# Loading ScalarE's tables by one-column activations, and another order of two halves' units behind a recurrence

## The chip, the cores and the metric

The kernel runs as one program on the 8 cores of one Trainium2 chip. Each core takes 4 of the 32 batch rows (256 tokens), and no core speaks to another. The metric is the device time in microseconds (us) of the slowest core.

## The reference

The input is x of 32 x 64 x 128 and a context of the same shape, in float32. Eight layers follow each other, each on a layer norm of x and added to x. `_layernorm` subtracts the mean and divides by a square root.

```python
x = x + L0_xattn(norm(x), ctx)   # 16-head attention
x = x + L0_ffn(norm(x))          # low rank, gelu
x = x + L1_xattn(norm(x), ctx)   # LSTM over 64 steps, each step attends to the context
x = x + L1_ffn(norm(x))          # mixture of 8 experts and a shared one, silu
x = x + L2_xattn(norm(x), ctx)   # mLSTM: exp, log of a sigmoid, then a norm per head
x = x + L2_ffn(norm(x))          # quantised linear, convolution over 3, silu, quantised linear
x = x + L3_xattn(ctx, norm(x))   # attention at 5 sampled places per head (16 heads)
x = x + L3_ffn(norm(x))          # mixture of experts, top 2 of 8
```

## The kernel before

Everything lies in SBUF with the 128 channels on the partitions and tokens in the free dimension. The LSTM of layer 3 is a chain of 64 steps that goes through TensorE, ScalarE and VectorE several times a step. The other layers are cut into units and put beside it. Layers up to 2 run for the first quarter of the time steps ahead of the recurrence (norms 1 and 2 stand there) and for the rest within it.

Layers 4 to 7 are cut into two halves by time, half 0 (c = 0) and half 1 (c = 1). Their stages are norm4, mix4 (mixture), norm5, lstm5 (the mLSTM), heads5 (the norm per head), norm6, ffn6, norm7, and then the sampled attention, d7. Half 0's stages run inside the second half of the recurrence, in thirds of a step, by `units_beside`. Its last pieces (the hidden layer's quantising in ffn6, its transposes `hq`, the `out` projection, and norm7) and its d7 are left over when the recurrence ends. Half 1 can begin only then. Behind both halves come d7 of half 1, norm8 and the last mixture, m8.

Behind the recurrence every engine issues the two halves side by side. `side_by_side` always takes the work whose next unit has the lowest slot, and the first work, half 0, on a tie. Half 1's unit n has slot 3n (`beside_slot`). Half 1's units are counted in `units_alone`: norm4 1 and 2, mix4 from 3 to 14, norm5 15 and 16, lstm5 17 to 24 (abs 18, run 19, rows and scan 20, picks and exps 21 to 23, the last sums 24), heads5 25 and 26, norm6 27 and 28, ffn6 29 to 37 (quantising 29, turn 30, up 31, mids and convolution 32 and 33, tanh and silu 34, h transposes 35, hq 36, out 37), norm7 38 and 39. Half 0's rest has the slots of the table `AFTER`: 0 and 1 are quantising, 2 is `hq`, 3 is `out`, 4, 5 and 8 are norm7's centre, variance and spread. Its d7 has slot 5 x unit + 15 (`sampled_slot`). The units of d7 are 0 (query), 1 and 3 (offsets and their transposes), 4 to 8 and 10 to 14 (ten chunks; in each a spread matmul L1870, an Abs on ScalarE L1976 called a hat, a clamp on VectorE L1939 also called a hat, and a sample on TensorE L1855), 9 and 15 (the last sample of each half of the heads, and the scores, L1916 to L1921), 16 (weighting of the values, L1927 to L1932), 17 and 18 (transpose L1884 and projection L1886), 19 (the add to x). The copy of sampled values (L1966) belongs to units 11 and 15, the Exp (L1969) to 12 and 15, the first weighting to 13.

Each engine takes its instructions in the order in which the program issued them. ScalarE's functions need tables: the program writes none of the loads, they are put in ahead of the activation that needs a function which the loaded table lacks. One table holds Exp and Tanh, another Exp and Ln, another Sqrt; Square, Copy, Abs and Identity run without a load of their own in the profile.

Half 1's norms are `ln_tensor`, `ln_scalar` and `ln_vector`: a matmul that subtracts the mean, a Square (L172), a matmul that averages (L164), a Sqrt (L174), a reciprocal (L177) and a product (L182). Half 0's norms avoid the Sqrt: GpSimd finds the inverse root by Newton steps (L234 to L239) and two matmuls (L209) spread it.

`l_fill(n)` issues n matmuls (L811) whose result nobody reads.

## Time and profile before

| | us |
|---|---|
| median of 3 runs | 502.69 (501.71 to 504.16) |
| the profiled execution | 502.26 |
| its span on the slowest core, core 2 | 500.7 |
| spans of the eight cores | 495.5 to 500.7 |
| TensorE matmul busy | 389.4 (78%) |
| VectorE busy | 276.6 (55%) |
| ScalarE busy | 165.4 (33%) |
| GpSimd busy | 57.5 (11%) |

The profile was taken on the slowest core. Times in its rows are us from the start of the span, then the duration. The recurrence ends at about 343 us. Idle time before an instruction stands in brackets, with the engine that ended it. Some 1.6 us of the execution lie outside the span. The busy shares are means over stages with different limits, so the rows below are taken stage by stage.

### The profile page before, as it was taken

Reading aid. Unit: us, or ns where it says so; the run is one execution under the profiler, and the core shown is the slowest. Engines: PE = TensorE matmul, PEld = TensorE weight load, DVE = VectorE, ACT = ScalarE, POOL = GpSimd, SP = SyncE. Lnnn points to the kernel's source line nnn. Section 1 sums busy time; section 2 is a strip of 40 time slices with the busy share of each in tenths; the row PEclk is TensorE's granted clock in tenths of the full one; section 3 lists DMA queues with packets and bytes.
Section 4 is the critical chain, followed back from the end, with each engine's and each line's share of the span. In section 5 each row is a group of like instructions: output and inputs, shape, how many; then the busy total and the mean of one; then the engine's idle time right before and its main releaser. Section 6 shows DMA issues by size and latency. Waiting matters only on the chain.

```text
span 500.7 us, 18271 instructions; the slowest of 8 cores (495.5 to 500.7 us)
## 1 busy us (share of the span) xinstructions
PE 389.4 (78%) x7780; PEld 261.7 (52%) x7780; DVE 276.6 (55%) x1066; ACT 165.4 (33%) x587; POOL 57.5 (11%) x183
## 2 busy tenths in 40 slices
PE   3476988787788888789989988886797865674797
PEld 2464455544545444566656544443686643452475
DVE  1321555656575566657755565665264456355754
ACT  2026253322434332323332233343215234352211
POOL 1540013322110001340012002000100000000000
PEclk9695599977899997979996679996578555977999
DMA  8200243342320000000000000000000000000000
GB/s 223 72 4 1 83 113 91 100 109 72 105 79 3 3 3 2 3 3 3 3 4 1 3 3 3 1 3 2 2 0 3 0 3 0 1 3 0 2 0 12
DMA packets 3825, 14.04 MB, mean 28 GB/s; under 512 B 544, under 2 KB 672, under 8 KB 3488
## 3 DMA queue, kind: packets, MB, share of 16 engines
q1 hardware_dynamic: 3744, 12.87, 9.1%
q8 instruction: 62, 1.02, 0.8%
q14 instruction: 19, 0.16, 0.1%
HBM read 12.73 MB, written 0.13 MB: 26 GB/s over the span
## 4 chain that ended last, share of the span: by engine, by line
PE 46%; DVE 27%; ACT 16%; issue 9%; DMA 2%; POOL 1%; POOLq 0%; SPq 0%; DVEq 0%
PE ps L817 5%; PE ps L811 4%; PE ps L828 4%; ACT l_p L882 4%; PE ps L848 4%; DVE l_uv L862 3%; DVE l_pt L871 3%; ACT l_tt L878 3%; PE ps L293 2%; DVE l_ct L864 2%; ACT l_tc L880 2%; DVE l_nmax L869 2%; DVE l_tt L863 2%; DVE l_hm L867 2%; DMA pack_attn<-in_attn 2%
## 5 line engine op out<-in xcount | busy, mean ns | idle before, releaser
L811 PE MATMUL ps<-l_fill 128*128 128x384 bf16 x222 | 55.9, 369 | 1.2 <-ACT ln_r L174 0.8
L828 PE MATMUL ps<-l_cq,l_hm 128*4 128x64 f32 x512 | 20.2, 234 | 24.2 <-DVE l_hm L867 24.0
L882 ACT ACTIVATE l_p<-ps,l_nmax 128x65 f32<-128x65 f32 x64 | 20.3, 317 | 53.4 <-DVE l_nmax L869 53.2
L862 DVE SCALAR_TENSOR_TENSOR l_uv<-l_tt 128x64 f32<-128x64 f32 x64 | 16.4, 256 | 35.8 <-ACT l_tt L878 35.7
L878 ACT ACTIVATE l_tt<-ps 128x96 f32<-128x96 f32 x64 | 16.1, 251 | 46.9 <-PE ps L817 46.2
L885 ACT ACTIVATE l_y<-ps,l_rcp 128x32 f32<-128x32 f32 x64 | 18.4, 288 | 39.6 <-PE ps L848 38.0
L817 PE MATMUL ps<-pack_lstm,l_attn 128*4 128x128 f32 x504 | 28.0, 298 | 2.8 <-DVE l_attn L874 1.4
L803 PE MATMUL ps<-pack_lstm,xn 128*4 128x128 f32 x512 | 29.2, 306 | 1.2 <-DVE xn L182 1.2
L811 PEld LDWEIGHTS ps<-l_fill 128*128 128x128 bf16 x222 | 20.0, 107 | 19.1 <-issue 11.0
L833 PE MATMUL ps<-pack_lstm,l_hm 128*32 128x128 f32 x512 | 29.2, 301 | 0.0
L870 DVE TENSOR_TENSOR l_ch<-l_cw,ps 128x256 f32<-128x256 f32 x64 | 27.0, 422 | 2.9 <-PE ps L833 2.8
L880 ACT ACTIVATE l_tc<-l_ct 128x4 f32<-128x4 f32 x64 | 13.2, 206 | 46.4 <-DVE l_ct L864 46.4
L838 PE MATMUL ps<-pack_lstm,l_hm 128*4 128x128 f32 x504 | 28.4, 299 | 0.0
L869 DVE TENSOR_REDUCE l_nmax<-ps 128x1 f32<-128x65 f32 x64 | 14.4, 225 | 23.5 <-PE ps L828 22.9
L874 DVE STREAM_TRANSPOSE l_attn<-l_y 128x32 f32<-128x32 f32 x64 | 13.5, 212 | 22.0 <-ACT l_y L885 21.4
L828 PEld LDWEIGHTS ps<-l_cq,l_hm 128*4 128x4 f32 x512 | 7.0, 84 | 34.1 <-DVE l_hm L867 33.2
L177 DVE RECIPROCAL ln_r<-ln_r 128x124 f32<-128x124 f32 (+3 forms) x9 | 9.3, 1031 | 28.1 <-ACT ln_r L174 28.1
L234 POOL TENSOR_SCALAR lnc_y<-lnc_v 64x2 int32<-64x2 int32 (+3 forms) x9 | 1.7, 187 | 199.5 <-DVE lnc_v L223 199.5
L848 PE MATMUL ps<-l_ch,l_pt 128*4 128x32 f32 x1024 | 20.2, 199 | 4.9 <-DVE l_pt L871 0.3
L841 PE MATMUL ps<-l_sum,pack_lstm 128*4 128x1 f32 x512 | 13.6, 165 | 12.2 <-ACT l_p L882 12.0
L841 PEld LDWEIGHTS ps<-l_sum,pack_lstm 128*4 128x4 f32 x512 | 7.2, 85 | 28.9 <-ACT l_p L882 26.8
L1976 ACT ACTIVATE shared<-ps,pack_mid 128x512 f32<-128x512 f32 x20 | 13.4, 686 | 13.5 <-PE ps L1870 13.3
(397 smaller groups left out, 867.0 us busy)
## 6 DMA issues: line engine op xcount, KB each, us to landing
pack_moe<-in_moe SPq DMA_DIRECT2D x16, 433.0 KB, 3.6
pack_lstm<-in_lstm SPq DMA_DIRECT2D x1, 1634.5 KB, 14.3
pack_attn<-in_attn SPq DMA_DIRECT2D x1, 1048.5 KB, 8.9
pack_mid<-in_mid SPq DMA_DIRECT2D x2, 485.5 KB, 3.5
pack_mid<-in_mid SPq DMA_DIRECT2D x2, 485.0 KB, 3.6
pack_first<-in_first SPq DMA_DIRECT2D x1, 448.0 KB, 4.0
pack_ffn<-in_ffn SPq DMA_DIRECT2D x1, 402.5 KB, 10.1
out_x<-pack_first SPq DMA_DIRECT2D x1, 128.0 KB, 1.9
```

The source lines that it names most:

```text
L803: nc.tensor.matmul(g[32 * j:32 * j + B], xn[:, t:TOK:T], w_x[:, j, :], start=True, stop=False)
L811: nc.tensor.matmul(ps[:, SC, 128:128 + FILL], l_fill16[:, 0:128], l_fill16[:, 0:FILL], start=True, stop=True)
L817: mm = nc.tensor.matmul(g[32 * j:32 * j + B], l_attn[:, t - 1, 0:B], w_a[:, j, :], start=False, stop=True)
L828: mm = nc.tensor.matmul(score[32 * j:32 * j + B, 0:T], l_hm[:, cut(j, B)], l_cq[:, cut(j, T)], start=False, stop=True)
L833: mm = nc.tensor.matmul(hpart[t % 2][32 * b:32 * b + 32], l_h[:, b:b + 1].broadcast_to([128, 32]), v["wout_h"], start=True, stop=True)
L838: nc.tensor.matmul(g[32 * j:32 * j + B], l_h, w_h[:, j, :], start=False, stop=False)
L848: mm = nc.tensor.matmul(ctxt[t % 2][32 * j:32 * j + B], l_pt[:, 32 * k:32 * k + B], l_ch[:, k, cut(j, 32)], start=k == 0, stop=k == 1)
L862: nc.vector.scalar_tensor_tensor(l_uv[:, :, :], l_tt[:, 0:2, :], 1.0, l_tt[:, 2:5:2, :], ALU.add, ALU.mult).wait_op(l_tanh_ready, t + 1, G ...
L869: nc.vector.tensor_reduce(l_nmax[:, :], score, AX.X, ALU.max, negate=True).wait_op(l_scored, t + 1, GE).then_inc(l_max_ready, 1)
L870: nc.vector.tensor_tensor(l_ch[:, :, :], l_cw[:, :, :], spread(hpart[t % 2], 1, 2), ALU.add).wait_op(l_hp_ready, t + 1, GE).then_inc(l_ch_ ...
L878: nc.scalar.activation(l_tt[:, 0:3, :].rearrange("p a b -> p (a b)"), gates_of(t)[:, 0:96], ACT.Tanh, scale=0.5).wait_op(l_gates_ready, t ...
L882: nc.scalar.activation(l_p[:, :], score, ACT.Exp, bias=l_nmax[:, :], accum_out=l_sum[:, :]).wait_op(l_max_ready, t + 1, GE).then_inc(l_exp ...
```

## The change

A helper, `table`, issues an activation of one column with a given function, whose result nobody reads; the load of that function's table is then put ahead of it. `ln_scalar` calls it ahead of its Square unless `early` is given. For half 1's norm4, norm5 and norm6 `early` is given; a call stands where half 1's work begins (Sqrt), behind mix4's last Tanh (Sqrt), behind norm5 (Exp) and behind norm6 (Exp).

The second edit gives half 0's left-over units other slots. The third takes eight fills with their waits away from ffn6's h transposes, moves two waits to the hq transposes, and puts four fills behind norm4's averaging matmul.

```diff
+        table_of = sb("table_of", [128, 16])
+        tables = itertools.count()
+
+        def table(function):
+            at = next(tables)
+            nc.scalar.activation(table_of[:, at:at + 1], eps_ln[:, :], function)
+
+        def ln_scalar(act, h, n, cols, eps, early=False):
             yield h
+            if not early:
+                table(ACT.Sqrt)
             nc.scalar.activation(ln_q[:, 0:cols], ps[:, LNB, 0:cols], ACT.Square)...
             yield h + 1
             nc.scalar.activation(ln_r[:, 0:cols], ps[:, LNB, 256:256 + cols], ACT.Sqrt, bias=eps[:, :])...
...
                 yield u["h", k]
                 if k == 0:
-                    if c == 1:
-                        pe.wait_ge(d7_scored, 2)
-                        pe.wait_ge(d7_v_copied, 2)
-                        pe.wait_ge(b6_u_ready, FB * (c + 1))
-                        l_fill(4)
-                        pe.wait_ge(b6_conv, FB * (c + 1))
-                        l_fill(4)
                     pe.wait_ge(b6_silu, c + 1)
...
                 yield u["hq", k]
                 if k == 0:
                     if c == 1:
+                        pe.wait_ge(d7_scored, 2)
+                        pe.wait_ge(d7_v_copied, 2)
                         l_fill(7)
...
                     yield from ln_tensor(pe, u[stage]["at"], ln_index(c, which), src, cols, *weights, alone=which == 4)
+                    if which == 0:
+                        l_fill(4)
...
-                return ln_scalar(act, u[stage]["at"], ln_index(c, which), cols, eps)
+                return ln_scalar(act, u[stage]["at"], ln_index(c, which), cols, eps, early=which in (0, 1, 3))
+            if c == 1:
+                table(ACT.Sqrt)
             yield from norm("norm4", 0, na, eps_ln)
             if c == 0:
                 yield from ms_scalar(act, u["mix4"])
             else:
                 yield from mx_scalar(act, u["mix4"]["at"], c)
+                table(ACT.Sqrt)
             yield from norm("norm5", 1, na, eps_ln)
+            if c == 1:
+                table(ACT.Exp)
             yield from l5_scalar(act, u["lstm5"], c)
             yield from norm("heads5", 2, na, eps_head)
             yield from norm("norm6", 3, na, eps_ln)
+            if c == 1:
+                table(ACT.Exp)
             yield from b6_scalar(act, u["ffn6"], c)
             yield from norm("norm7", 4, NB, eps_ln)
...
         def sampled_slot(unit):
-            return 5 * (unit - SAMPLED) + 15
+            return 5 * (unit - SAMPLED) + 20
...
-        AFTER = {0: 1, 1: 2, 2: 4, 3: 7, 4: 8, 5: 10, 8: 13}
+        AFTER = {0: 1, 1: 2, 2: 7, 3: 8, 4: 10, 5: 11, 8: 17}
```

## Rows read from the trace of the kernel before

**Rows 1.** The page: the chain that ended last, shares by engine

```profile
PE 46%; DVE 27%; ACT 16%; issue 9%; DMA 2%; POOL 1%; POOLq 0%; SPq 0%; DVEq 0%
```

**Rows 2.** Grouped lines, ScalarE: count, busy us and mean ns, idle us before

```profile
L174 ACT ACT_TABLE_LOAD x7 | 9.0, 1283 | 0.1
```

**Rows 3.** Timeline (start, us, what, idle before), ScalarE, heads5 and norm6

```profile
405.25 0.27 ACT L172 ACTIVATE ln_q<-ps 128x124 f32<-128x124 f32 x1 [2.01 <-PE ps L160]
405.55 1.28 ACT L174 ACT_TABLE_LOAD   x1
406.84 0.36 ACT L174 ACTIVATE ln_r<-ps,eps_head 128x124 f32<-128x124 f32 x1
...
409.81 0.27 ACT L172 ACTIVATE ln_q<-ps 128x124 f32<-128x124 f32 x1 [2.03 <-PE ps L160]
410.97 0.36 ACT L174 ACTIVATE ln_r<-ps,eps_ln 128x124 f32<-128x124 f32 x1 [0.88 <-PE ps L164]
```

**Rows 4.** Timeline, ScalarE and TensorE, norm 2

```profile
47.71 0.31 ACT L174 ACTIVATE ln_r<-ps,eps_ln 128x64 f32<-128x64 f32 x1
...
46.45 0.69 PE L164 MATMUL ps<-ln_q,pack_first 128*128 128x64 f32 x2 [0.31 <-ACT ln_q L172]
```

**Rows 5.** Timeline, TensorE, behind the recurrence

```profile
345.43 1.09 PE L1691 MATMUL ps<-pack_first,b_hq 128*128 128x128 f32 x4 [0.53 <-DVE b_hq L1645]
...
347.28 2.05 PE L1697 MATMUL ps<-b_hqt,pack_mid 128*128 128x128 f32 x8 [0.35 <-ACT b_hqt L1739]
...
357.02 1.08 PE L209 MATMUL ps<-pack_first,lnc_y 64*128 64x64 f32 x4 [2.10 <-POOL lnc_y L239]
...
361.00 1.22 PE L976 MATMUL ps<-mx_xn,pack_moe 128*128 128x124 f32 x4
```

**Rows 6.** Timeline, ScalarE, norm4

```profile
348.45 0.36 ACT L174 ACTIVATE ln_r<-ps,eps_ln 128x124 f32<-128x124 f32 x1
```

**Rows 7.** Timeline, ScalarE and TensorE, norm5 and lstm5

```profile
383.20 0.36 ACT L174 ACTIVATE ln_r<-ps,eps_ln 128x124 f32<-128x124 f32 x1
...
381.94 0.48 PE L164 MATMUL ps<-ln_q,pack_first 128*128 128x124 f32 x2 [0.36 <-ACT ln_q L172]
...
388.05 0.60 PE L1477 MATMUL ps<-l_logf,pack_mid 128*128 128x8 f32 x2 [0.16 <-DVE l_logf L1522]
```

**Rows 8.** Timeline, TensorE, the second value sum of lstm5

```profile
400.79 0.66 PE L1855 MATMUL ps<-d_kvb,shared 128*32 128x32 f32 x32 [1.29 <-DVE shared L1939]
```

**Rows 9.** Timeline, VectorE, half 0's first weighting and half 1's quantising

```profile
409.12 0.21 DVE L1927 TENSOR_REDUCE d_sum<-d_sc 128x8 f32<-128x40 f32 x1
...
410.37 0.70 DVE L1932 TENSOR_REDUCE d_ctok<-shared 128x64 f32<-128x320 f32 x1
...
413.41 0.42 DVE L1635 TENSOR_REDUCE b_amax<-ps 62x2 f32<-62x256 f32 x1 [0.46 <-PE ps L1656]
```

**Rows 10.** Timeline, VectorE and TensorE, ffn6 of half 1

```profile
415.52 0.48 DVE L1916 TENSOR_TENSOR shared<-ps,d_qt 128x320 f32<-128x320 f32 x1
...
418.30 2.04 PE L1668 MATMUL ps<-b_xqt,pack_mid 128*128 128x124 f32 x8 [2.11 <-ACT b_xqt L1727]
...
423.15 2.77 PE L811 MATMUL ps<-l_fill 128*128 128x384 bf16 x8
425.71 0.98 PE L1681 MATMUL ps<-pack_first,b_h 128*128 128x128 f32 x4
```

**Rows 11.** Timeline, TensorE, ffn6's hq transposes and out projection; ScalarE, d7_first

```profile
429.46 0.63 PE L1691 MATMUL ps<-pack_first,b_hq 128*128 128x128 f32 x4 [1.62 <-DVE b_hq L1645]
430.85 1.13 PE L1697 MATMUL ps<-b_hqt,pack_mid 128*128 128x128 f32 x8 [0.77 <-ACT b_hqt L1739]
...
436.22 0.20 ACT L1960 ACTIVATE d_first<-eps_ln 128x1 f32<-128x1 f32 x1
```

**Rows 12.** Stretches: busy us (and count) of PE, PEld, DVE, ACT, POOL; granted clock; DMA

```profile
368.00:370.00 2.00, 2.00 (x15) 1.75 (x14) 1.55 (x6) 0.46 (x2) 0.00 (x0) 0.89 0.00 0
...
426.00:428.00 2.00, 1.83 (x11) 1.09 (x9) 1.17 (x4) 0.00 (x0) 0.00 (x0) 0.88 0.00 0
```

More of the change, by code:

```diff
@@ L168, in ln_tensor @@
                 l_fill(5)
-        def ln_scalar(act, h, n, cols, eps):
+        table_of = sb("table_of", [128, 16])
[4 more added lines that the diff above has]
+        def ln_scalar(act, h, n, cols, eps, early=False):
             yield h
+            if not early:
+                table(ACT.Sqrt)
             nc.scalar.activation(ln_q[:, 0:cols], ps[:, LNB, 0:cols], ACT.Square).wait_op(ln_centred, n + 1, GE).then_inc(ln_squared, 1)
```

## The prediction

> **What bounds the kernel now.** Read the profile in this order. The chain that ended last [rows 1] gives 46% to TensorE, 27% to VectorE, 16% to ScalarE and 2% to DMA: latency, handed from engine to engine, not one full engine. So a table load counts only where the chain goes through ScalarE at that moment. The grouped lines [rows 2] show seven loads of 1283 ns in the norms. The timelines then show what each is beside. In heads5 the Sqrt starts when the load ends; in norm6, one stage later and without a load, it starts 1.16 us after the Square begins [rows 3]. The stretch behind the recurrence, from 343 us, is where both edits work: a recurrence step has no load, and its chain is untouched. All sums are for core 2, the slowest; its execution took 502.26 us beside a span of 500.7, and the median of the runs is 502.69, so a shift found in the trace is taken from 502.7.
>
> **How the new order is found.** Each engine issues the two halves' units by slot. Half 1's unit n sits at slot 3n in both kernels. Half 0's tail sits at 1, 2, 4, 7, 8, 10, 13 before and at 1, 2, 7, 8, 10, 11, 17 after; its attention's unit n moves from 5n + 15 to 5n + 20; on a tie half 0 goes first. I worked out which neighbours change. ScalarE and VectorE issue in order, so a half-0 unit that waits holds half 1 up.
>
> **Norms 1 and 2 (before the recurrence).** Now the mean matmul (0.69) is ready before the load ends: it could end at 46.45 + 0.69 = 47.14, the Sqrt starts at 47.71 [rows 4]. Hoisted, the load and its one-column activation (0.20, as the kernel's own d7_first takes [rows 11]; 1.5 together) fit into the idle time ahead of the Square. Gain 0.5 each: **-1.05** (0 to -1.3, if norm 1 is idle for another reason).
>
> **Seam.** Now half 0's hq transposes (1.09, from 345.43) and their copy stand ahead of norm4's mean matmul and Sqrt, and the load too: the Sqrt starts only at 348.45 [rows 5, 6]. Afterwards the mean matmul takes the transposes' place and the Sqrt starts near 346.1, 2.35 earlier. But then come four fills (0.32 to 0.35 each, as eight take 2.77 in [rows 10]), the transposes, the copy and the out matmuls (2.05), all ahead of the router; so gate(0) moves by little. What is won is the wait for GpSimd's inverse root: now TensorE idles 2.10 us ahead of the spread (L209) and gate(1) starts at 361.00 [rows 5]; afterwards up(0), down(0) and the first weight spread fill that wait and the query projection falls behind up(1). My walk through the matmuls puts gate(1) at 358.9, 2.1 earlier. The projection (1.2) comes back later, one sampling piece (0.4) leaves the stage: **-1.5** at mix4's end (bounds -4, if the fills bring the higher clock here, to -0.5, if other idle time opens).
>
> **norm5 and lstm5.** The Sqrt could start at 382.46, behind the mean matmul, instead of 383.20 [rows 7]: 0.74. But the load put behind mix4's last Tanh delays half 0's first hat by 0.3, and VectorE's x add waits behind that hat: **-0.5**. lstm5's Exp load looks like 1.28 on the path. It isn't: the matmul that needs its result (L1477) waited only 0.16 us for it [rows 7], and TensorE had been busy until then. Also the hoisted load stands ahead of a hat, which stands ahead of the gate add. I take 0.15, and set it against what slot 60 adds: a spread (0.54) that moves ahead of the row transposes, while the scores of half 0 leave VectorE there. Net **+0.4** (0 to +0.6; -1.2 if TensorE runs at the higher clock and is early).
>
> **sums.** Now the second value sum (L1504) waits for a sample that waits for a copy on ScalarE: 1.29 us of idle time and 0.66 of work [rows 8]. One slot group later this stands behind the sums, beside VectorE's normalising: **-1.35** (-1.9 to -0.8).
>
> **heads5 and norm6.** heads5's hoisted load gives 1.59 - 1.16 = 0.43: **-0.45** [rows 3]. But half 0's Exp moves from slot 75 to 80, between the Sqrt of heads5 and norm6. It needs the Exp table, so norm6's Sqrt, for which nothing is hoisted, needs a load again between Square and Sqrt: **+0.4**. Two loads more than before in all. The Trainium skill (ScalarE: Activation LUTs, "What ACT_TABLE_LOAD costs") puts a switch at 2.66 us, with a drain behind the 1.28 us load; the trace shows none, as the Sqrt starts at 406.84, where 405.55 + 1.28 ends. By the page the norms would give back 1.38 each more, some 7 us over five norms; nothing of it is in the sum.
>
> **ffn6, the two losses.** Half 0's weighting of half its values takes VectorE from 409.12 to 411.07, now in a hole between heads5 and norm6 [rows 9]. It moves to slot 85, behind norm6's multiply and ahead of half 1's quantising (slot 87). Worse, the hat ahead of it waits for ScalarE, where the Exp load hoisted behind norm6's Sqrt stands in front. Hat until Sqrt + 3.0, weighting 1.95, so the quantising starts 4.9 us behind the Sqrt instead of 2.44 (413.41 against 410.97): **+2.5** (bounds 0 and +2.8). Then a gain: TensorE's 2.11 us of idle time ahead of the up projections (L1668), of which 1.7 is the old load and half 0's scores, goes. But the last scores (from 415.52, a first operation of 0.48 and three more, some 1.55) now come behind those projections and one more sample, and ScalarE's exps wait for them ahead of half 1's mids; the second weighting (1.95) comes between the convolution and the silu. From up projection to h transposes: 7.4 us now [rows 10]. Sample (0.66), scores and exps come ahead of the mids, +2.2; the weighting stands partly beside ScalarE's Tanh, +1.3; the eight fills, which end behind the silu, go, -0.65: 2.85 longer, less the 1.7. Net **+1.15** (-0.5 to +2).
>
> **Clock, norm7, norm8.** The eight fills taken out stand right ahead of the rise to the higher clock (0.88 granted over 426 to 428 us [rows 12]). Low, the four transposes take 1.09 and the out projection 2.05 [rows 5]; high, 0.63 and 1.13 [rows 11]. The seven fills left stand after the h transposes, so I expect the rise some 2.8 us later: only the transposes pay, **+0.5** (0 to +2.5, with out projection, norm7 and the query matmuls low too). norm7's Sqrt gains 0.75 at the higher clock or 0.43 at the lower: **-0.65**. norm8's mean matmul (256 columns at the low clock) ends with the load: 0.
>
> Sum: -1.05 - 1.5 - 0.5 + 0.4 - 1.35 - 0.45 + 0.4 + 2.5 + 1.15 + 0.5 - 0.65 = -0.55. So about 502.1 us.
>
> **Rivals.** *A: the fills at the seam raise the clock.* Four fills and matmuls with fewer gaps; now the granted clock comes up only at 368 us [rows 12]. If it rises near 349, the out projection, up and gate pairs and three items of the mixture run at high rows: 0.9 at the out projection and 2.5 to 3 in the mixture. Total near -4: 498.7. Against it: the transposes and waits between are many. *B: the weighting does no harm.* If half 0's attention runs late enough that VectorE takes it elsewhere, or the quantising would have waited anyway, +2.5 is gone: 499.6. For it speaks that the hole ends only 0.46 ahead of the quantising; against it, the order is strict. *C: slower, by the clock behind ffn6.* If the seven fills alone don't raise it before the out projection, transposes, out projection, norm7's two matmuls and the query matmuls all run low, +2.0 on the sum (transposes 0.46, out projection 0.92, the other matmuls at the same ratio, less the 0.5 already counted): 504.1, and 505.3 with ffn6's upper bound (+0.85) and the weighting's (+0.3). It decides once the rise comes later than the out projection. *D: the hoisting does nothing.* If a load chosen for the one-column Exp doesn't hold Ln, one more load stands between Exp and Ln: at most +0.7 there. This lies inside the range.
>
> **How the numbers follow.** The forecast has 0.46, A 0.18, B 0.16, C 0.20. Half a per cent, 2.5 us, is about what a measurement of this kernel tells from no change: below 500.2 is faster, above 505.2 slower. Faster: A's 0.18, 0.1 of B, 0.02 of the rest, 0.30. Slower: most of C, 0.13, and 0.03 of the forecast, where its losses take their upper bounds: 0.16. Same: 0.54. The range reaches to A on one side and past C's 504.1 on the other, 498.7 to 504.9.
>
> **What would show it.** Right: no load between Square and Sqrt in norms 1, 2, 4, 5, heads5, 7, 8, but one in norm6; two loads more; gate(1) of half 1 some 2 us earlier behind the recurrence; the second value sum without idle time ahead; VectorE's L1927 to L1932 directly ahead of L1635 in ffn6, and again between L1712 and L1715; the granted clock low at the hq transposes. Wrong: norm6's Square to Sqrt unchanged; quantising 2.5 us behind norm6's Sqrt as now; a high clock in mix4 from its first items; the recurrence itself shorter or longer.

## The result, and the profile after

The changed kernel takes 499.37 us (median; 497.06 to 504.41) against 502.34 (500.56 to 506.21) for the kernel before in the same comparison: a ratio of 0.9936, 95% interval 0.9915 to 0.9958. It is 3.2 us faster by this ratio and 3.0 by the medians. The forecast was 502.1, a shift of -0.55. The time lies inside the stated range of 498.7 to 504.9, but the case that the prediction held likeliest, "no change to be measured", is not what happened. The profiled execution took 500.78 us, its slowest core is now core 5 with a span of 499.2, and the eight spans go from 490.6 to 499.2.

The slowest of eight cores is a rough measure, because each core's clock takes its own course. So beside it stands the mean of the eight spans, averaged over all timed executions: 498.0 before and 494.4 after (0.2 the standard error of each), 3.6 less.

The page's shares of the chain that ended last; they answer to [rows 1]:

```profile
PE 48%; DVE 26%; ACT 14%; issue 8%; DMA 2%; POOL 1%; POOLq 0%; SPq 0%; DVEq 0%
```

ScalarE's share fell from 16% to 14%, although it now executes more loads. The grouped lines of ScalarE after (count, busy us and mean ns, idle before) say where they went; they answer to [rows 2]:

```profile
L175 ACT ACT_TABLE_LOAD x10 | 12.8, 1283 | 1.5 <-DVE eps_head L2333 1.3
L175 ACT ACTIVATE table_of<-eps_ln 128x1 f32<-128x1 f32 x10 | 2.0, 204 | 0.1
...
L183 ACT ACT_TABLE_LOAD x1 | 1.3, 1283 | 0.0
```

The seven loads ahead of a Sqrt are down to one, and ten stand at one-column activations of 0.20 us each. The one that is left is norm6's. Timeline of ScalarE after, heads5 and norm6, core 5; it answers to [rows 3]:

```profile
397.90 1.28 ACT L175 ACT_TABLE_LOAD   x1
...
400.69 0.37 ACT L183 ACTIVATE ln_r<-ps,eps_head 128x124 f32<-128x124 f32 x1 [0.88 <-PE ps L164]
401.12 0.69 ACT L1980 ACTIVATE shared<-ps,pack_mid 128x512 f32<-128x512 f32 x1
401.83 1.28 ACT L1973 ACT_TABLE_LOAD   x1
403.12 0.24 ACT L1973 ACTIVATE d_sc<-d_sc 128x40 f32<-128x40 f32 x1
403.67 0.28 ACT L181 ACTIVATE ln_q<-ps 128x124 f32<-128x124 f32 x1 [0.31 <-PE ps L160]
403.96 1.28 ACT L183 ACT_TABLE_LOAD   x1
405.25 0.36 ACT L183 ACTIVATE ln_r<-ps,eps_ln 128x124 f32<-128x124 f32 x1
405.64 1.28 ACT L175 ACT_TABLE_LOAD   x1
...
407.04 0.67 ACT L1980 ACTIVATE shared<-ps,pack_mid 128x512 f32<-128x512 f32 x1
```

Half 0's Exp (L1973) now stands between the Sqrts of heads5 and norm6 and brings a load of its own, norm6 needs one back, and the one hoisted behind it (405.64) holds up the hat at 407.04. These three loads start as soon as ScalarE is free, and norm6's Sqrt follows its load at once. The Sqrt of heads5 waits no longer for a load, but 0.88 us for the mean matmul. VectorE after, behind it; it answers to [rows 9]:

```profile
408.09 0.22 DVE L1931 TENSOR_REDUCE d_sum<-d_sc 128x8 f32<-128x40 f32 x1
...
409.33 0.69 DVE L1936 TENSOR_REDUCE d_ctok<-shared 128x64 f32<-128x320 f32 x1
409.94 0.40 DVE L1644 TENSOR_REDUCE b_amax<-ps 62x2 f32<-62x256 f32 x1
...
421.96 0.69 DVE L1936 TENSOR_REDUCE d_ctok<-shared 128x64 f32<-128x320 f32 x1
422.57 0.68 DVE L1719 SCALAR_TENSOR_TENSOR b_h<-b_th,b_h 128x512 f32<-128x512 f32 x1
```

The quantising starts 4.69 us behind the Sqrt (409.94 - 405.25), directly behind the first weighting; the second weighting ends where the silu (L1719) starts. TensorE after, ffn6; it answers to [rows 10, 11]:

```profile
413.15 2.04 PE L1677 MATMUL ps<-b_xqt,pack_mid 128*128 128x124 f32 x8 [0.44 <-ACT b_xqt L1731]
...
423.40 1.09 PE L1683 MATMUL ps<-pack_first,b_h 128*128 128x128 f32 x4
424.28 2.25 PE L820 MATMUL ps<-l_fill 128*128 128x384 bf16 x7
427.24 0.63 PE L1695 MATMUL ps<-pack_first,b_hq 128*128 128x128 f32 x4 [0.72 <-DVE b_hq L1654]
...
428.64 1.13 PE L1701 MATMUL ps<-b_hqt,pack_mid 128*128 128x128 f32 x8 [0.55 <-ACT b_hqt L1743]
```

The idle time ahead of the up projections fell from 2.11 to 0.44. The hq transposes take 0.63 us on this core, the row of 2.4 GHz. On six of the other seven they take 1.08 or 1.09, the row of 1.2 GHz, as the part on the prediction shows below. The seam of core 5 on TensorE, against [rows 5]:

```profile
345.10 1.49 PE L820 MATMUL ps<-l_fill 128*128 128x384 bf16 x4
346.38 1.06 PE L1695 MATMUL ps<-pack_first,b_hq 128*128 128x128 f32 x4
348.21 2.05 PE L1701 MATMUL ps<-b_hqt,pack_mid 128*128 128x128 f32 x8 [0.77 <-ACT b_hqt L1743]
...
355.02 1.22 PE L972 MATMUL ps<-mx_hid,pack_moe 128*128 128x124 f32 x4 [0.31 <-DVE mx_hid L1033]
...
356.79 1.08 PE L218 MATMUL ps<-pack_first,lnc_y 64*128 64x64 f32 x4 [0.34 <-POOL lnc_y L248]
357.80 1.21 PE L985 MATMUL ps<-mx_xn,pack_moe 128*128 128x124 f32 x4
```

TensorE waits 0.34 us for GpSimd ahead of the spread instead of 2.10, since the first item's down projection (L972) fills the time. The recurrence ends at 342.3 here and 343.0 on core 2 before, so the second item's gate (L985) comes 15.5 us behind it instead of 18.0. The norms' Sqrts of core 5 (norms 2, 4 and 5), which answer to [rows 4, 6, 7]:

```profile
46.36 0.32 ACT L183 ACTIVATE ln_r<-ps,eps_ln 128x64 f32<-128x64 f32 x1 [0.78 <-PE ps L164]
...
345.35 0.37 ACT L183 ACTIVATE ln_r<-ps,eps_ln 128x124 f32<-128x124 f32 x1 [0.88 <-PE ps L164]
...
378.67 0.37 ACT L183 ACTIVATE ln_r<-ps,eps_ln 128x124 f32<-128x124 f32 x1 [0.62 <-PE ps L164]
```

All wait for the mean matmul now. And TensorE at lstm5's value sums, against [rows 8]: the sample still waits 1.29 us for the copy, but behind the last sum (395.52).

```profile
395.52 0.43 PE L1513 MATMUL ps<-l_e,l_ones 128*32 128x62 f32 x8
...
398.13 0.65 PE L1859 MATMUL ps<-d_kvb,shared 128*32 128x32 f32 x32 [1.29 <-ACT shared L1970]
```

**Where core 5 is not typical.** The granted clock (the column behind POOL's busy time) of core 3 and of core 5 after, beside each other, in two stretches of the seam:

```profile
348.00:350.00 2.00, 1.49 (x14) 1.07 (x12) 1.26 (x8) 0.55 (x2) 0.29 (x2) 1.00 0.00 0
...
358.00:360.00 2.00, 2.00 (x14) 1.81 (x13) 1.02 (x3) 0.34 (x1) 0.00 (x0) 0.78 0.00 0
```

```profile
348.00:350.00 2.00, 1.79 (x8) 1.78 (x8) 0.00 (x0) 1.35 (x2) 0.00 (x0) 0.50 0.00 0
...
358.00:360.00 2.00, 2.00 (x9) 1.67 (x10) 0.90 (x3) 0.55 (x2) 0.00 (x0) 0.50 0.00 0
```

Core 3 is at 2.4 GHz (1.00) from 346 to 352 us, falls back, and is at 2.4 again before 360. Core 5 stays at 1.2 GHz (0.50) until after 360. Cores 0 to 4 and 7 are up early, from 5.0 to 11.8 us behind the end of the recurrence, as core 3 is; 5 and 6 are not. The lasting rise comes 18.6 to 19.0 us behind the recurrence's end on seven cores and 22.3 behind it on core 6; before, it came 25.5 us behind it on seven cores and 21.6 on core 4, with nothing early on any. So sizes are read below from the mean over the eight cores of each profile.

**Stage by stage.** Each row runs from the start of one instruction to the start of the next one named. "Loads" is the run with only the loads moved, "order" the run with only the new slots (the first two experiments).

| stage, mean of 8 cores, us | before | after | loads | order |
|---|---|---|---|---|
| norm1's Sqrt to the recurrence | 10.71 | 10.15 | 10.07 | 10.67 |
| recurrence | 291.1 | 291.6 | 291.4 | 290.9 |
| its end to norm4's Sqrt | 5.42 | 3.06 | 4.01 | 3.49 |
| to the mixture's 2nd Tanh | 13.80 | 12.22 | 14.25 | 11.83 |
| to its last Tanh | 15.49 | 15.43 | 14.66 | 15.55 |
| to norm5's Sqrt | 5.32 | 4.84 | 4.83 | 5.00 |
| to the pick matmuls of lstm5 | 9.36 | 8.77 | 8.70 | 9.55 |
| to the Abs of its sums | 9.34 | 7.64 | 9.34 | 7.64 |
| to heads5's Sqrt | 4.92 | 4.69 | 4.49 | 5.10 |
| to norm6's Sqrt | 4.13 | 4.56 | 4.13 | 4.56 |
| to ffn6's quantising | 2.44 | 4.69 | 2.83 | 3.76 |
| to its silu | 11.21 | 12.63 | 10.54 | 13.29 |
| to the add to x | 7.55 | 7.62 | 7.74 | 9.45 |
| to norm7's Sqrt | 2.56 | 1.79 | 2.02 | 2.52 |
| to norm8's Sqrt | 28.51 | 27.52 | 28.09 | 27.97 |
| to the end (m8) | 35.63 | 36.97 | 36.07 | 36.03 |

### The profile page after: what moved, and what is told of

It reads as the page before. It is cut to its first block, busy times and chain, and to the rows that moved or that the text cites. A ratio compares the mean times of both kernels' runs of the same rounds, so it can differ in the third digit from the quotient of the medians.

```text
span 499.2 us, 18273 instructions; the slowest of 8 cores (490.6 to 499.2 us)
## 1 busy us (share of the span) xinstructions
PE 391.2 (78%) x7776; PEld 262.1 (52%) x7776; DVE 275.8 (55%) x1066; ACT 170.8 (34%) x599; POOL 56.9 (11%) x183
## 4 chain that ended last, share of the span: by engine, by line
PE 48%; DVE 26%; ACT 14%; issue 8%; DMA 2%; POOL 1%; POOLq 0%; SPq 0%; DVEq 0%
PE ps L826 5%; PE ps L837 4%; PE ps L820 4%; PE ps L857 4%; ACT l_p L891 4%; DVE l_pt L880 3%; PE ps L302 3%; DVE l_uv L871 3%; ACT l_tt L887 2%; DVE l_ct L873 2%; ACT l_tc L889 2%; DVE l_tt L872 2%; DVE l_nmax L878 2%; DVE l_hm L876 2%; DMA pack_attn<-in_attn 2%
## 5 line engine op out<-in xcount | busy, mean ns | idle before, releaser
L837 PE MATMUL ps<-l_cq,l_hm 128*4 128x64 f32 x512 | 20.4, 235 | 22.7 <-DVE l_hm L876 22.4
L883 DVE STREAM_TRANSPOSE l_attn<-l_y 128x32 f32<-128x32 f32 x64 | 13.5, 211 | 22.2 <-ACT l_y L894 21.6
L850 PE MATMUL ps<-l_sum,pack_lstm 128*4 128x1 f32 x512 | 13.7, 166 | 12.0 <-ACT l_p L891 11.8
L857 PEld LDWEIGHTS ps<-l_ch,l_pt 128*4 128x4 f32 x1024 | 11.6, 88 | 11.1 <-DVE l_pt L880 11.0
```

Source lines behind the costliest of these rows:

```text
L837: mm = nc.tensor.matmul(score[32 * j:32 * j + B, 0:T], l_hm[:, cut(j, B)], l_cq[:, cut(j, T)], start=False, stop=True)
L857: mm = nc.tensor.matmul(ctxt[t % 2][32 * j:32 * j + B], l_pt[:, 32 * k:32 * k + B], l_ch[:, k, cut(j, 32)], start=k == 0, stop=k == 1)
```

## The experiments

Twelve kernels ran; each ratio is to the kernel before, measured beside it, and "mean of cores" is the steadier measure named above (498.0 before, 494.4 for the change). Its standard error is 0.1 to 0.5 us, and the kernel before gave 497.9 to 498.1 in each comparison, so kernels of different comparisons can be set side by side in it, down to about half a microsecond. The stages come from one profiled execution of each kernel.

| run | median us | ratio (95% interval) | mean of cores |
|---|---|---|---|
| loads alone | 496.81 | 0.9891 (0.9865 to 0.9916) | 492.3 |
| order alone | 502.72 | 0.9999 (0.9981 to 1.0017) | 497.6 |
| change without seam fills | 497.78 | 0.9902 (0.9868 to 0.9936) | 492.4 |
| split slots | 495.03 | 0.9864 (0.9833 to 0.9895) | 491.4 |
| change with eight fills kept | 501.63 | 0.9986 (0.9967 to 1.0006) | 495.7 |
| split slots, eight fills kept | 495.27 | 0.9866 (0.9831 to 0.9902) | 490.0 |
| change without Exp behind norm6 | 498.35 | 0.9928 (0.9898 to 0.9958) | 493.4 |
| loads and left-over units | 493.98 | 0.9853 (0.9818 to 0.9887) | 489.9 |
| the same, attention split at 12 | 495.75 | 0.9848 (0.9812 to 0.9884) | 489.6 |
| loads, hq and out alone | 497.67 | 0.9892 (0.9861 to 0.9923) | 492.7 |
| loads, spread alone | 493.65 | 0.9826 (0.9783 to 0.9870) | 489.4 |
| loads, left-over units, seam fills | 495.27 | 0.9874 (0.9840 to 0.9907) | 489.6 |

### 1 and 2. Loads alone, order alone

Loads alone: the changed kernel with the slots and fills of before.

```diff
-                    if which == 0:
-                        l_fill(4)
...
+            return 5 * (unit - SAMPLED) + 15
+        AFTER = {0: 1, 1: 2, 2: 4, 3: 7, 4: 8, 5: 10, 8: 13}
```

> The one-column activations alone, slots and fills as before. The stages are taken per core and averaged over the cores (before / changed kernel, us): start to the first recurrence step 49.18 / 47.99; seam, end of the recurrence to norm5's Square, 38.44 / 34.69; norm6's Sqrt to the quantising of ffn6 2.44 / 4.69. Theory 1 (each term by itself, as forecast): -1.2 ahead of the recurrence, -0.5 at norm5, -0.4 at heads5, -0.7 at norm7, no load and no loss at norm6, -0.9 in ffn6 where the old load stood ahead of half 0's Exp; seam within 1.3 of before, the clock up as late as before. About -4 in all. Theory 2 (the hoists pay only together with the new order, since they hold up half 0's hats): -1.2 to -2 in all.

Order alone: the kernel before with both new slot rules and nothing else; all fills as before.

```diff
-            return 5 * (unit - SAMPLED) + 15
+            return 5 * (unit - SAMPLED) + 20
-        AFTER = {0: 1, 1: 2, 2: 4, 3: 7, 4: 8, 5: 10, 8: 13}
+        AFTER = {0: 1, 1: 2, 2: 7, 3: 8, 4: 10, 5: 11, 8: 17}
```

> The new slots alone, loads where they were, eight fills kept at ffn6's h transposes, none at norm4. Theory 1 (the seam gain is the filled wait for the inverse root): seam 36 to 36.5, -2 to -2.4 against before. Theory 2 (rival A: the four fills bring the clock up at the seam, and most of the gain is that): seam 37 or more, and the granted clock comes up as late as before. Both: second value sum -1.4 to -1.7, heads5 and norm6 without hoists, weighting ahead of the quantising costs +1.6 to +2.3, ffn6 +1.5 or more. In all within 1.5 of before, slower rather than faster.

Measured: 496.81 with the loads alone, so half of the change is better than all of it; 502.72, no difference, with the order alone. The table says why. The order shortens the seam, from the recurrence's end to norm5's Square, from 38.44 to 34.28 us by itself, and the loads shorten it to 36.91; together they give 34.69, so the loads add nothing on top of the order there. What the order wins there and in the sums (1.70) it loses in heads5 and norm6 (0.6), at the quantising (1.3), up to the silu (2.1) and behind it (1.9). In the loads' column none of these losses stands, but for 0.4 at the quantising and 0.2 behind the silu. Loads alone came out 5.8 us under the kernel before in the mean of cores, more than theory 1's 4. Order alone has no fills at the seam and no load moved, and its seam is still shorter than the 37 of theory 2; its granted clock went up early, 8.3 to 8.6 us behind the recurrence, on five of eight cores.

### 3. The change without the seam's four fills

```diff
-                    if which == 0:
-                        l_fill(4)
```

> The changed kernel without the four fills behind norm4's averaging matmul. Theory 1 (the fills are only 1.3 us more ahead of the router): seam stage 0.5 to 1.2 shorter than the changed kernel's 34.69. Theory 2 (rival A): seam stage 1 to 2.5 longer, and the granted clock stays low on all cores until half 1's second item.

The seam took 34.86 us against 34.69 of the change, so neither theory's size came. The clock rose early all the same, on seven of eight cores between 344 and 350 us, though later than with the fills: 8.5 us behind the recurrence instead of 5.0, and for 3.4 us instead of 6.8. So the fills bring the early rise forward, but they are not what shortened the seam. The whole came out 1.6 us faster than the change (2.0 on the mean of cores); the profile shows 1.1 of that in m8, far behind the edit. The last run below, in which half 0's attention is not shifted, has no such cost of the fills.

### 4. Split slots

Half 0's attention units up to 12 shifted by 5 slots, 13 and later at their old ones, and half 0's first Exp directly behind its copy (one chunk earlier): so both weightings stand where they stood before, the sums' gain stays.

```diff
-            behind = ({6: copy_values, 7: exps}, {8: copy_values, 9: exps})[c]
+            behind = ({6: (copy_values, exps)}, {8: (copy_values,), 9: (exps,)})[c]
...
-            return 5 * (unit - SAMPLED) + 20
+            return 5 * (unit - SAMPLED) + (20 if unit - SAMPLED < 13 else 15)
```

> The changed kernel, but half 0's attention goes back to slots 5n + 15 from unit 13 on, and its first Exp is issued with the copy of values (unit 11), ahead of heads5's hoisted load. Theory 1 (both losses come from where half 0's work now stands): norm6 without a load, -0.4; norm6's Sqrt to the quantising back to 2.4 to 2.8, about -2; quantising to silu about -1.5; the gains at the seam and at the sums kept. 4 us less than the changed kernel, 495 to 496. Theory 2 (the losses are paid elsewhere anyway, as VectorE must do the work once): no stage sum moves by more than 1.

495.03, 4.3 us under the change. The quantising stands 2.83 us behind norm6's Sqrt (the change: 4.69), and the silu 10.54 behind that (12.63), 2.83 and 10.54 with the loads alone. So the two losses that the prediction named in ffn6 come from half 0's units from 13 on, the weightings among them, and are avoidable; the run doesn't part the weightings from the copy, scores and projection that moved back with them. But norm6's Sqrt came at 5.08, 0.95 later than the 4.13 of the kernel before: its load is gone, as theory 1 had it, but one more spread and sample of half 0 stand ahead of its first matmul, which starts 3.10 us behind heads5's Sqrt (core 0) instead of 2.17 in the change. And from the silu to the add it took 8.35 us, to norm7's Sqrt 2.27: this is the next two runs' question.

### 5 and 6. The eight fills put back, on the change and on the split slots

```diff
                     if k == 0:
+                    if c == 1:
+                        pe.wait_ge(d7_scored, 2)
+                        pe.wait_ge(d7_v_copied, 2)
+                        pe.wait_ge(b6_u_ready, FB * (c + 1))
+                        l_fill(4)
+                        pe.wait_ge(b6_conv, FB * (c + 1))
+                        l_fill(4)
```

> The changed kernel with the eight fills and their waits put back ahead of ffn6's h transposes of half 1; everything else as changed. It prices the clock term behind ffn6 (+0.5) by itself. Theory 1 (the prediction's: the eight fills bring the rise early enough for the transposes): from the silu to the add to x 7.1 us on the mean of the cores instead of 7.6, from the up projections to the silu unchanged, as the fills lie in a gap of TensorE; 0.5 us less in all. Theory 2 (the longer ffn6 gives the clock time to rise in any case, and the fills only occupy TensorE behind a silu that is later than they are): both stretches stay within 0.2 us of the changed kernel, and so does the time. Theory 3 (the fills delay the h transposes): up to 0.65 us more.

> The kernel with both weightings of half 0 at their old places (the run before this with the lowest time, 495.03), with the eight fills and their waits put back ahead of the h transposes. There the silu comes 4 us earlier than in the changed kernel, but the stretch from silu to add to x is 8.35 us against 7.6, and norm7 2.27 against 1.8. Theory 1 (the clock is low there because the eight fills are missing): 7.5 and 1.8, 1.2 us less, near 493.8. Theory 2 (the low clock comes from the phase of the whole stage and not from eight fills): no change within 0.3 us. Theory 3: the fills hold up the transposes, 0.65 us more.

On the change they cost 1.86 us from the silu to the add (9.48), 2.3 us in the time and 1.3 in the mean of cores. All three theories missed this size. The second weighting's transpose stands ahead of them on TensorE, and it waits for VectorE's weighting, which now ends at the silu; so all eight run behind it, one after the other, ahead of the h transposes. These start 3.1 us behind the silu instead of 0.8, 2.25 later. The clock effect of theory 1 is there as well: the hq transposes take 0.63 us on all eight cores, and that gives 0.4 back. Core 5:

```profile
419.86 0.45 PE L1893 MATMUL ps<-pack_first,d_ctok 128*128 128x128 f32 x1 [7.02 <-DVE d_ctok L1941]
420.20 2.71 PE L820 MATMUL ps<-l_fill 128*128 128x384 bf16 x8
422.71 1.06 PE L1690 MATMUL ps<-pack_first,b_h 128*128 128x128 f32 x4
```

On the split slots, where nothing holds them up, theory 1 holds: 7.41 and 1.82 us instead of 8.35 and 2.27, 1.4 us on the mean of the profile's cores and 1.4 in the timed mean of cores; the median of the slowest core does not show it. TensorE, core 0, the out projection without the eight fills and with them:

```profile
418.11 2.05 PE L1701 MATMUL ps<-b_hqt,pack_mid 128*128 128x128 f32 x8 [0.77 <-ACT b_hqt L1743]
```

```profile
422.54 1.13 PE L1706 MATMUL ps<-b_hqt,pack_mid 128*128 128x128 f32 x8 [0.77 <-ACT b_hqt L1748]
```

2.05 us is the row of 1.2 GHz, 1.13 that of 2.4. The mechanism of rival C, a rise that comes too late for the out projection, is real; it happens on six cores of eight in run 4, and on none in the change, where the out projection takes 1.13 us on all eight.

### 7. The change without the Exp hoisted behind norm6

```diff
             yield from norm("norm6", 3, na, eps_ln)
-            if c == 1:
-                table(ACT.Exp)
```

> The changed kernel without the one-column Exp behind norm6; the Exp load then stands ahead of half 0's or half 1's next Exp or Tanh. It prices the claim that the hat ahead of the first weighting waits for the hoisted load. Theory 1 (it does): from norm6's Sqrt to the quantising 3.8 us instead of 4.7, and the load comes back behind it ahead of the exps or the Tanh, 0.6 of it visible: total 0.3 us less. Theory 2 (the load is hidden behind the product and the transposes, and only the weighting's 1.95 us costs): the quantising stays at 4.7 and the total rises by up to 0.7 us, where the load comes back.

Quantising 3.76 us behind the Sqrt instead of 4.69, silu 13.29 behind that instead of 12.63: -0.93 and +0.66 in the stretches from the Sqrt to the quantising and from the up projections to the silu, in all 17.05 instead of 17.32 from Sqrt to silu. Theory 1, to the tenth; the time, 1.0 us under the change's in the median and in the mean of cores, moved further in its direction. The hoisted load does hold up the hat and the weighting, as the prediction had it.

### 8. Loads moved, only half 0's left-over units at new slots

The first run's kernel with this line; no seam fills, the eight kept.

```diff
+        AFTER = {0: 1, 1: 2, 2: 7, 3: 8, 4: 10, 5: 11, 8: 17}
```

> The table loads moved and half 0's seven left-over units at their new slots, but half 0's sampled attention at its old slots and all fills of before (none behind norm4, eight ahead of the h transposes). It parts the seam's gain between the left-over units and the shift of the attention by 5 slots. Theory 1 (the left-over units alone give it, and every loss in norm6 and ffn6 is the attention's): from the end of the recurrence to norm5's Square 34.8 us instead of 36.9 with the loads alone, the value sums again 9.3 us, heads5 to silu as with the loads alone; total 2 us under the run with the loads alone, near 494.7. Theory 2 (the seam's gain needs the later sampling pieces): the seam stays at 36.0 or more and the total within 1 us of the loads alone. Theory 3 (the prediction's size, 1.5 in all of which 1.4 is the load): 36.7, no change.

493.98, 5.4 us under the change. The seam is 34.82, the value sums 9.34, and from heads5 to the silu every stage is that of the loads alone. Theory 1: the seam's gain belongs to the seven left-over units, the losses from heads5 to the silu to the shifted attention. Against the change this run differs in the fills too. The shift by itself stands between run 12 below and run 5, which differ in `sampled_slot` alone: 489.6 and 495.7 in the mean of cores, so it costs 6 us with the eight fills kept.

### 9. The same with attention units 0 to 11 shifted

```diff
-            return 5 * (unit - SAMPLED) + 15
+            return 5 * (unit - SAMPLED) + (20 if unit - SAMPLED < 12 else 15)
```

> The kernel of the run before (loads moved, left-over units at the new slots, all fills of before, 493.98), with half 0's attention units 0 to 11 shifted by 5 slots and 12 and later at their old slots. So the samples and the copy come behind the second value sum, while the first Exp (unit 12, slot 75) still stands ahead of heads5's Sqrt and both weightings where they were. Theory 1 (each of the attention's losses belongs to the units behind 11, the gain in the sums to the ones up to it): sums 7.64 us instead of 9.34, norm6's Sqrt 4.13 behind heads5's, quantising 2.8 behind that, heads5 4.5 to 4.7; 1.3 us less than the run before, near 492.7. Theory 2 (with unit 11 and unit 12 both at slot 75, the last sample, copy, scores and exps crowd ahead of heads5's matmul and Sqrt): the sums gain 1.5, heads5 loses as much, no change.

The sums gave their 1.70, norm6's Sqrt stands at 4.13, and heads5's Sqrt came at 6.71 instead of 4.49: theory 2. 495.75 us, 489.6 against 489.9 in the mean of cores. ScalarE and TensorE, core 5:

```profile
396.55 1.28 ACT L175 ACT_TABLE_LOAD   x1
...
397.96 0.26 ACT L181 ACTIVATE ln_q<-ps 128x124 f32<-128x124 f32 x1
```

```profile
398.27 0.79 PE L164 MATMUL ps<-ln_q,pack_mid 128*128 128x124 f32 x2 [1.28 <-ACT ln_q L181]
```

Copy, hat and Exp stand ahead of the hoisted Sqrt load now, there is no idle time left to hide it in, and the Square waits for it.

### 10 and 11. Which left-over unit carries the seam

Both from run 8: hq and out alone at their new slots, and the spread alone at its new slot.

```diff
+        AFTER = {0: 1, 1: 2, 2: 7, 3: 8, 4: 8, 5: 10, 8: 13}
```

> As the last run of the batch before (493.98), but of half 0's left-over units only the hq transposes and the out projection are at the new slots (7 and 8); norm7's centre, variance and spread stay at 8, 10 and 13. It asks which part of the seam's order gives the gain that the loads alone don't (36.9 us to 34.8 from the recurrence's end to norm5's Square). Theory 1 (the prediction's: norm4's Sqrt comes early by this part, but the second item's gate waits for the spread, which stands ahead of it): norm4's Sqrt at 3.06 us, second Tanh of the mixture within 0.7 us of where the loads alone have it (18.3 us behind the recurrence), seam 36 or more. Theory 2 (norm4's earlier Sqrt carries through, and the clock rises earlier with it): 34.8 as before.

```diff
+        AFTER = {0: 1, 1: 2, 2: 4, 3: 7, 4: 8, 5: 10, 8: 17}
```

> The other part: of the left-over units only norm7's spread is at its new slot (17 instead of 13), hq, out, centre and variance at 4, 7, 8 and 10 as before; loads moved, fills as before. Theory 1 (the wait for GpSimd's inverse root is what the order wins): norm4's Sqrt stays at 4.0 us as with the loads alone, the second Tanh of the mixture comes 1.5 to 2.3 us earlier than its 18.3, and the seam is 35 to 35.5. Theory 2 (that wait would be filled by nothing that the mixture needs): 36.9. In both runs the granted clock of each core over 344 to 366 us says how much of the difference is the clock and how much is order: the items cost 1.22 us in each matmul group at 1.2 GHz and 0.61 to 0.76 at 2.4.

hq and out alone: norm4's Sqrt at 3.06, 0.95 earlier than with the loads alone, and still a seam of 38.56, longer than their 36.91. Spread alone: Sqrt at 4.01, seam 35.06, and 493.65 us, the lowest median of all, though not to be told from run 8's 493.98. TensorE on core 1 at the spread, with hq and out alone, and with the spread alone:

```profile
349.43 1.08 PE L218 MATMUL ps<-pack_first,lnc_y 64*128 64x64 f32 x4 [2.09 <-POOL lnc_y L248]
```

```profile
348.52 1.22 PE L972 MATMUL ps<-mx_hid,pack_moe 128*128 128x124 f32 x4 [0.31 <-DVE mx_hid L1033]
...
350.31 1.09 PE L218 MATMUL ps<-pack_first,lnc_y 64*128 64x64 f32 x4 [0.36 <-POOL lnc_y L248]
```

One slot number (17 for 13) puts the first item's down projection into the 2.09 us of waiting. On core 1, all at 1.2 GHz up to there in both, the second Tanh comes 17.04 us behind the recurrence against 18.37 with the loads alone: 1.33 us of pure order. The clock's lasting rise then comes 18.6 to 20.9 us behind the recurrence instead of 22.0 to 22.7 (20.0 on one core), and the stretch up to the last Tanh gives another 0.6. With hq and out alone it comes at 23.7 to 25.6.

### 12. The seam fills added to run 8

```diff
+                    if which == 0:
+                        l_fill(4)
```

> The kernel with the loads moved and the seven left-over units at their new slots (493.98; on all eight cores 35.6 us from norm8's Sqrt to the end), with the changed kernel's four fills behind norm4's averaging matmul added and nothing else. In the profiles so far the last mixture took 36.9 to 37.5 us instead of 35.6 on 26 of 40 cores of kernels with these fills and on 7 of 64 of kernels without. Theory 1 (the fills, 140 us earlier, put the clock's rises and falls at other places, and the last mixture's start into a low stretch): the last mixture is long on four or more of the eight cores, the mean over the cores 1 to 2 us up, median near 495.5. Theory 2 (chance of the single profiles): at most two cores long, the time within 0.5 us of 493.98. At the seam itself the first Tanh comes 0.35 us earlier where the clock rises by 348 us and 1.3 later where it doesn't.

m8 took 35.6 us on all eight cores: theory 2. Mean of cores 489.6 against 489.9, no difference; the medians of the slowest core (495.27 and 493.98) have intervals that overlap. The first Tanh came at 8.04 us on six cores and at 9.67 on two, against 8.39 on all: at the first Tanh the fills win 0.35 us where the clock rises early and lose 1.28 where it doesn't.

## Why the prediction was right or wrong

Forecast and measured by its own terms, us, means over the eight cores of before and after:

| term | forecast | measured |
|---|---|---|
| norms 1 and 2 | -1.05 | -1.2 |
| seam, to mix4's end | -1.5 | -4.0 |
| norm5 | -0.5 | -0.5 |
| lstm5 | +0.4 | -0.6 |
| sums | -1.35 | -1.7 |
| heads5 | -0.45 | -0.2 |
| norm6's load | +0.4 | +0.4 |
| weighting ahead of quantising | +2.5 | +2.25 |
| ffn6, up to the add | +1.15 | +1.1 |
| clock behind ffn6 | +0.5 | +0.4 |
| norm7 | -0.65 | -0.8 |
| sum | -0.55 | -4.85 |
| not forecast: recurrence +0.5, d7 -1.0, m8 +1.3 | 0 | +0.85 |

The two sums give -4.0, which is what lies between the two profiles' means (498.1 and 494.1); the timed mean says -3.6. The norms' -1.2 is the least certain: half of it lies ahead of norm 1's Sqrt, and there the order alone, with no load moved, was 0.9 us shorter than the kernel before as well. From norm 1's Sqrt to the recurrence, norm 2's load gave 0.56 here and 0.54 to 0.70 in every other run with the loads moved, 0.04 in the one without.

That the time fell inside the range is partly luck. By the prediction's own terms the shift was -4.85, and 502.7 less that is 497.9, below the range's lower end; the recurrence and m8, which had no term, brought it back.

**Right.** Norm 2's load, norm6's extra load, the weighting and its hat (run 7), the quantising at 4.69 behind the Sqrt (forecast 4.9), norm4's Sqrt 2.36 us earlier behind the recurrence (forecast 2.35), the sample behind the sums, the spread that stops waiting for GpSimd (run 11), the net loss in ffn6. Rival B, that the weighting does no harm, is false: run 4 moves it back ahead of norm6, and is 3.0 us faster in the mean of cores. Rival D is false: no second load stands between Exp and Ln (on core 5 they run at 381.70 and 381.94 us). Some small readings were off: in norm5 the mean matmul ends at 381.94 + 0.48 = 382.42, not 382.46. The Trainium skill gives 2.66 us for a switch to another table (ScalarE: Activation LUTs, "What ACT_TABLE_LOAD costs"), and by an estimate from it each norm would have given 1.38 more. The trace doesn't agree: norm 2's load gave 0.56 us, with its forecast at 0.5, so the measured 1.28 decides.

**Wrong: the seam's size.** "My walk through the matmuls puts gate(1) at 358.9, 2.1 earlier" was nearly right: core 5 shows 2.5. The step that failed is the one that followed, that of this "the projection (1.2) comes back later" and 1.5 is left. It was worked out with every matmul at 1.2 GHz until 368 us. On core 6, where the clock rises late, the last Tanh comes 32.93 us behind the recurrence against 34.9 on seven cores before: -2.0, near the forecast, though even here the lasting rise comes 3.3 us earlier than before. On cores 0 to 4 and 7 it comes at 30.15 to 30.26. There the clock was up early as well: the last 2.7 us are clock. On core 5, with the lasting rise of those cores but no early one, it comes at 31.49, so 1.3 of the 2.7 us belong to the early rise. The high clock in mix4 from its first items is one of the signs that the prediction named for being wrong. It is rival A's effect in six cores of eight, but not by A's cause: without the fills (run 3) the clock rises early too, 3.5 us later, and the seam is as long within 0.2 us. The filled wait goes with it: where the 2.1 us ahead of the spread are filled, the lasting rise comes earlier (run 11), where they stay it doesn't (run 10). Why one core of the same program gets it and another doesn't stays open.

**Wrong: lstm5.** The prediction took the hoisted Exp load to be worth 0.15, since the matmul that needs the result "waited only 0.16 us". A short wait of one matmul says only that TensorE had other work, not that the work behind is not late. From norm5's Sqrt to that matmul it was 4.84 us on every core before; after, it is 3.98 on six cores, where the granted clock falls 4 us behind the Sqrt, and 5.1 on the two where it falls just ahead of the Sqrt (core 5) or 1.5 us behind it (core 6). With the order alone and no load moved it is 4.84 to 4.87 on six cores and 5.26 on two, so the hoisted load is what gives the 0.86. The bound of -1.2 named this case; the value taken didn't. The same 3.98 stands on six cores with the loads alone and on all eight in run 8.

**The clock behind ffn6: right, and core 5 hides it.** TensorE after, core 0:

```profile
421.26 1.09 PE L1695 MATMUL ps<-pack_first,b_hq 128*128 128x128 f32 x4 [0.52 <-DVE b_hq L1654]
...
423.12 1.13 PE L1701 MATMUL ps<-b_hqt,pack_mid 128*128 128x128 f32 x8 [0.45 <-ACT b_hqt L1743]
```

The hq transposes ran at 1.2 GHz (1.08 or 1.09 us) on six cores, in 0.98 us on core 6 and at 2.4 GHz (0.63) on core 5 alone; before, they took 0.63 or 0.64 on all eight. The out projection ran at 2.4 GHz on all eight. So what happened is the prediction's "only the transposes pay", +0.4 in the mean against +0.5. What the prediction missed is the other half of the edit: kept, the eight fills would have cost 1.9 us net behind the silu (run 5), where it had credited 0.65 for taking them out.

**Not foreseen.** m8 has no edit but takes 36.9 to 37.5 us on seven cores instead of 35.6. Timelines of ScalarE, core 2 before and core 5 after, and then the clock of core 5, core 6 and core 0 after:

```profile
471.91 0.58 ACT L1182 ACTIVATE mx_th<-ps 128x512 f32<-128x512 f32 x1
479.38 0.60 ACT L1182 ACTIVATE mx_th<-ps 128x512 f32<-128x512 f32 x1 [6.89 <-PE ps L1080]
```

```profile
468.97 0.58 ACT L1191 ACTIVATE mx_th<-ps 128x512 f32<-128x512 f32 x1
478.03 0.60 ACT L1191 ACTIVATE mx_th<-ps 128x512 f32<-128x512 f32 x1 [8.47 <-PE ps L1089]
```

```profile
474.00:476.00 2.00, 2.00 (x6) 1.14 (x4) 0.69 (x1) 0.00 (x0) 0.00 (x0) 0.50 0.00 0
```

```profile
474.00:476.00 2.00, 2.00 (x10) 1.41 (x9) 0.76 (x2) 0.59 (x1) 0.00 (x0) 1.00 0.00 0
```

```profile
458.00:460.00 2.00, 2.00 (x6) 1.64 (x5) 0.85 (x5) 0.60 (x1) 0.00 (x0) 0.51 0.00 0
```

Two things lie in this. On cores 1, 4, 5 and 7 the clock falls to 1.2 GHz for 3.4 us, 12.9 to 14.1 us behind norm8's Sqrt, that is behind the top-2 choice, in which TensorE has little to do, and not on core 6; it costs 1.6 us. On cores 0, 2 and 3 it doesn't fall there but rises late, 6.8 to 7.1 us behind norm8's Sqrt instead of the 0.8 to 1.2 before, so the first Tanh comes 5.80 us behind that Sqrt instead of 4.45; it costs 1.4. m8 was long in one of these ways on 7 cores of 8 in the change's profile, on none before and on 0 to 7 in the others. Run 3, the change without the seam's fills, has it on one core; run 12 has these fills without the attention's shift and has it on none; run 5 has both and has it on seven. So neither the fills nor the shift do it by themselves, and together they seem to. This rests on one profile of each kernel, and how it comes about stays open. Where d7's -1.0 comes from was not taken apart.

## What to carry to other kernels

A load moved into idle time pays what the chain waited for it and no more; before hoisting, look whose function stands between, since one foreign Exp brought two loads back here. When two streams share queues by slot, price each moved unit by itself: of all the new slots one, the spread behind the first item's down projection, carried the seam, and the shift of the attention cost 6 us on the mean of cores (runs 5 and 12). Judge such sums on the mean over the cores, not on the slowest alone: here the slowest core was the one of eight on which the hq transposes did not slow down.

## What the runs showed of the hardware

The same program on the same chip gives its cores different clock courses: the recurrence took 288.7 to 293.3 us on the eight cores before, the seam 34.14 to 36.92 after. These 2.8 us between cores of one execution are nearly as much as the whole change gave. And two edits that each shorten one stretch (loads 1.5, order 4.2 at the seam) gave 3.75 together with the fills, not 5.7. Half of the missing 1.9 stands at norm4's Sqrt, which the loads bring forward by 1.4, the order by 1.9 and both by 2.4; the rest was not taken apart.
